# Four-layer cross-attention and experts: query chunks 1 to 3 projected in the prologue of each attention, and a shorter pass for the maxima

## The edit

- Maxima: one matmul over the first 97 rows in every layer. In layer 2 this leaves out the second stack; the order of the products is changed so that the first stack holds the parts (key 0, query 0), (1, 0) and (0, 1). The scores themselves still use all six.
- "den": the sums are fetched by a turn of the whole tile (4 transposes) and a strided read by VectorE, in place of products with a selecting matrix.
- Queries of chunks 1 to 3: GpSimd normalises them, PE turns and projects them between the maxima of the prologue in banks 0 to 3 (one such piece after every third side job, where layer 0's own pieces stood after every fourth), ScalarE takes them out of PSUM, GpSimd splits them. In layers 1 to 3 SyncE stores all six parts before the first rows of maxima.
- The keys of layers 1 and 3 are loaded by the queue of GpSimd, once all have been stored.

```diff
+PRODUCTS = [(0, 0), (1, 0), (0, 1), (2, 0), (1, 1), (0, 2)]
...
-    if first and g < NG - 1:
-        d = g + 1
-        slots[1] = [("turn_x", d, half) for half in range(2)] + slots[1]
-        slots[3] = [("query", d, 0)] + slots[3]
-        slots[4] = [("query", d, 1)] + slots[4]
...
+        def load_keys(eng, L, g):
+
+            dh, nsub, hpg = ATT[L]["dh"], ATT[L]["nsub"], ATT[L]["hpg"]
+            done = s_kt[g] if L in (1, 3) else s_ks[g]
+            for i, (part, _) in enumerate(PRODUCTS):
+                src = k_parts[part].rearrange("(h d) s -> d h s", d=dh)[:, g * hpg:(g + 1) * hpg, :]
+                r, sub = (i, 0) if nsub == 1 else (i % 3, i // 3)
+                eng.dma_start(KS[r * dh:(r + 1) * dh, 4 * g + sub:4 * g + 4:nsub, :], src).then_inc(done, 16)
...
@@ -533,9 +531,14 @@
                     for u in range(4, 8):
                         store_key_parts(u)
                     wait_landed(kd)
-                    load_keys(0, 2)
-                    load_keys(0, 3)
-                store_max_rows(L, 0)
+                    load_keys(sp, 0, 2)
+                    load_keys(sp, 0, 3)
+                    store_max_rows(L, 0)
+                for d in range(1, NQ):
+                    for m in range(2):
+                        store_query_parts(d, m)
+                if L > 0:
+                    store_max_rows(L, 0)
...
@@ -550,12 +553,8 @@
                             if first:
                                 wait_landed(qd)
                             load_queries(L, (it, 3) if g == 0 else (it + 1, g - 1), (g + 3) % 4)
-                        if first and g < NG - 1:
-                            store_query_parts(g + 1, 0)
                         if not (last and g == NG - 1):
                             store_max_rows(L, (g + 1) % NG)
-                        if first and g < NG - 1:
-                            store_query_parts(g + 1, 1)
 
...
@@ -602,10 +601,6 @@
                         load_constant_rows(L + 1)
                     for u in range(8):
                         store_key_parts(u)
-                        if L != 1 and u % 4 == 3:
-                            wait_landed(kd)
-                            load_keys(L + 1, u // 2 - 1)
-                            load_keys(L + 1, u // 2)
 
                 items = f["EA"] if L != 2 else 4
...
+            def normalize_chunk(d):
+                if d > 1:
+                    pool.wait_ge(s_xt, xt.at())
+                for i in range(TPQ):
+                    t = d * TPQ + i
+                    last = pool.tensor_scalar(XNC[:, i, :], X[:, t, :], mv[:, t, 0:1], rstd[:, t:t + 1],
+                                              ALU.subtract, ALU.mult)
+                last.then_inc(s_xp, 1)
+                xt.step()
 
             def link(ins):
...
+                rs.step()
+                pool.wait_ge(s_rs, rs.at())
+                xt.step()
+                pool.wait_ge(s_xt, xt.at())
+                normalize_chunk(1)
                 if L == 0:
                     pool.wait_ge(s_kp, kp.at())
                     for u in range(4, 8):
                         split_keys(u, staged.take("key")[0])
                 pool.wait_ge(s_qp, qp.at())
-                for u in range(6):
+                for d in range(1, NQ):
+                    if d < NQ - 1:
+                        normalize_chunk(d + 1)
                     split_queries()
+                    split_queries()
+                xt.step(NQ)
                 fence(pool, fences)
                 if L < 3:
...
+                if L in (0, 2):
+                    for c in staged.landed["key"]:
+                        pool.wait_ge(c.sem, c.at())
+                    for g in range(NG):
+                        load_keys(pool, L + 1, g)
...
+                act.activation(warm[:], zero_col[:], ACT.Exp)
                 if L == 0:
                     copy_projections(0, 1)
-                for m in range(6):
-                    staged.take("query")
-                act.activation(warm[:], zero_col[:], ACT.Exp)
+                for d in range(1, NQ):
+                    xt.step()
+                    act.wait_ge(s_xt, xt.at())
+                    for half in range(2):
+                        act.activation(xnT[:, half, d * Q:(d + 1) * Q], PS[:, half, :], ACT.Copy).then_inc(s_xtc, 1)
+                    for m in range(2):
+                        qj.step()
+                        act.wait_ge(s_qj, qj.at())
+                        buf, before = staged.take("query")
+                        act.wait_ge(before[0], before[1])
+                        act.activation(QK[buf][:], PS[:, 2 + m, :], ACT.Identity, bias=BQS[:, m:m + 1],
+                                       scale=scale).then_inc(s_qe, 1)
 
...
+            def statistics_ahead():
+                statistics()
+                dve.sem_inc(s_rs, 1)
+
...
-                statistics()
+                statistics_ahead()
                 normalize_chunk(0)
...
-                        dve.reciprocal(RD[:, 0:nd], PS[:, bank, 0:nd]).then_inc(s_sf, 1)
+                        sums = PS[:, bank, :].rearrange("p (a w) -> p a w", w=pw)[:, :, dh]
+                        dve.reciprocal(RD[:, 0:nd], sums).then_inc(s_sf, 1)
                         dve.wait_ge(s_sf, sf.at())
                         dve.sem_inc(s_rd, 1)
-                    elif job[0] == "turn_x":
-                        _, d, half = job
-                        dve.tensor_copy(xnT[:, half, d * Q:(d + 1) * Q], PS[:, bank, :]).then_inc(s_sf, 1)
-                    elif job[0] == "query":
-                        _, d, m = job
-                        buf, before = staged.take("query")
-                        dve.wait_ge(before[0], before[1])
-                        dve.tensor_scalar(QK[buf][:], PS[:, bank, :], scale, BQS[:, m:m + 1],
-                                          ALU.mult, ALU.add).then_inc(s_sf, 1)
-                        dve.wait_ge(s_sf, sf.at())
-                        dve.sem_inc(s_qe, 1)
                     elif job[0] == "spread":
                         g = job[1]
...
-                        if first and g < NG - 1:
-                            normalize_chunk(g + 1)
...
@@ -1773,13 +1793,12 @@
 
                 ksc.step({0: 4 * 16, 1: 16, 2: 4 * 16, 3: 16}[L])
                 pe.wait_ge(s_ksc, ksc.at())
+                ks = ks_queues[L % 2]
                 for g in range(NG):
...
@@ -1819,29 +1833,17 @@
                     if job[0] == "max":
                         _, g, u, c = job
                         j, qt = u // TPQ, u % TPQ
-                        for sub in range(nsub):
-                            rows = 97 if sub == 0 else 96
-                            s = slot_of(j) + sub
-                            ks0 = (g * hpg + j) * nsub + sub
-                            last = mm(PS[:, bank, 0:CK[c]], QS[g][0:rows, s, qt * P:(qt + 1) * P],
-                                      KS[0:rows, ks0, CKO[c]:CKO[c] + CK[c]], start=sub == 0, stop=sub == nsub - 1)
+                        last = mm(PS[:, bank, 0:CK[c]], QS[g][0:97, slot_of(j), qt * P:(qt + 1) * P],
+                                  KS[0:97, (g * hpg + j) * nsub, CKO[c]:CKO[c] + CK[c]], start=True, stop=True)
                     elif job[0] == "turn":
                         last = pe.transpose(PS[0:units, bank, 0:P], MX[job[1] % 2][:, 0:units], ident[:])
                     elif job[0] == "den":
                         for i in range(TPQ):
-                            last = mm(PS[:, bank, i * hpg:(i + 1) * hpg], OS[job[1] % 2][:, i * P:(i + 1) * P],
-                                      sel[:, 0:hpg], start=True, stop=True)
+                            last = pe.transpose(PS[:, bank, i * P:(i + 1) * P], OS[job[1] % 2][:, i * P:(i + 1) * P], ident[:])
                     elif job[0] == "spread":
                         for i in range(TPQ):
                             last = pe.transpose(PS[:, bank, i * P:(i + 1) * P], RDX[:, i * P:(i + 1) * P], ident[:])
                         ot.step()
-                    elif job[0] == "turn_x":
-                        half = job[2]
-                        for i in range(TPQ):
-                            last = pe.transpose(PS[:, bank, i * P:(i + 1) * P], XNC[:, i, half * P:(half + 1) * P], ident[:])
-                        turned[0] = sf.n
-                    elif job[0] == "query":
-                        last = project_query(bank, job[1], job[2])
                     else:
                         i = job[1]
                         for g in range(NG):
@@ -1881,18 +1883,44 @@
                         used[0] += 1
                         last.then_inc(s_pv, 1)
 
+                def turn_ahead(d):
+                    if d == 1 and L == 0:
+                        pe.wait_ge(s_kc, kc.at())
+                    xp.step()
+                    pe.wait_ge(s_xp, xp.at())
+                    for half in range(2):
+                        for i in range(TPQ):
```

(58 more changed lines are left out.)

## The program it belongs to

```python
def _layernorm(x, axis=-1, eps=1e-05):
    m = jnp.mean(x, axis=axis, keepdims=True)
    v = jnp.var(x, axis=axis, keepdims=True)
    return (x - m) / jnp.sqrt(v + eps)
...
        q = x @ Wq.T + bq
        k = y @ Wk.T + bk
        v = y @ Wv.T + bv
...
        scores = jnp.einsum('bhqd,bhkd->bhqk', q, k) / math.sqrt(D_HEAD)
        attn = jax.nn.softmax(scores, axis=-1)
        out = jnp.einsum('bhqk,bhkd->bhqd', attn, v)
...
    x = x + _L2_xattn_ref(_layernorm(x, axis=-1), ctx_768, L2_xattn_Wq, ...)
    x = x + _L2_ffn_ref(_layernorm(x, axis=-1), L2_ffn_Wg, L2_ffn_bg, L2_ffn_We, L2_ffn_be)
```

## Baseline

| | before |
|---|---|
| median of 3 runs | 4466.54 us (4457.54 to 4476.59) |
| the profiled execution | 4481.04 us, span 4479.3 us |
| PE busy | 4004.6 us (89%) |
| VectorE busy | 2650.2 us (59%) |
| ScalarE busy | 1937.9 us (43%) |
| GpSimd busy | 322.4 us (7%) |
| mean granted TensorE clock | 0.926 of full speed |

### One profiled run, no edit

One profiled execution on the slowest core, in us unless ns is written; L12 is line 12 of the kernel. 1 busy time (PEld: TensorE's weight loads), 2 busy tenths in 40 slices (PEclk: granted clock), 3 DMA queues, 4 the chain that ended last, 5 costly groups with the idle time before them and its releaser, 6 DMA issues. The chain is left out here.

```text
span 4479.3 us, 60914 instructions
## 1 busy us (share of the span) xinstructions
PE 4004.6 (89%) x19174; PEld 1813.1 (40%) x19175; DVE 2650.2 (59%) x5801; ACT 1937.9 (43%) x2306; POOL 322.4 (7%) x588
## 2 busy tenths in 40 slices
PE   5999999799899999948993999998889999996894
PEld 2333333566333333335662343443532333333563
DVE  5888785445788888532224555443258887874122
ACT  1567667222166766712331334333103666763110
POOL 2100000200010000040002100000101000000202
PEclk8999999799699999958996999999697999997997
DMA  6000000400000000052104000000400000001145
GB/s 126 25 16 13 13 9 2 82 19 19 24 26 16 10 13 9 1 198 95 32 29 104 26 15 12 12 8 19 66 20 27 20 11 13 10 4 67 61 143 106
DMA packets 131861, 170.58 MB, mean 38 GB/s; under 512 B 30840, under 2 KB 111936, under 8 KB 129539
## 3 DMA queue, kind: packets, MB, share of 16 engines
q1 hardware_dynamic: 121986, 136.07, 11.7%
q0 software_dynamic: 9600, 31.04, 2.4%
HBM read 114.12 MB, written 54.66 MB: 38 GB/s over the span
## 5 line engine op out<-in xcount | busy, mean ns | idle before, releaser
L1257 DVE TENSOR_REDUCE mx<-ps 128x1 f32<-128x400 f32 (+1 forms) x3584 | 1809.0, 565 | 491.1 <-PE ps L1826 482.5
L986 ACT ACTIVATE probs<-ps,zero_col 128x1024 f32<-128x1024 f32 (+1 forms) x1040 | 1113.3, 1111 | 889.5 <-PE ps L1863 889.4
L1826 PE MATMUL ps<-k_stack,q_stack 97*128 97x400 bf16 (+3 forms) x4096 | 1219.5, 347 | 74.5 <-issue 34.8
L1863 PE MATMUL ps<-q_stack,k_stack 100*128 100x512 bf16 (+2 forms) x3328 | 1081.6, 382 | 4.0 <-ACT probs L986 4.0
L1877 PE MATMUL ps<-probs,v 128*32 128x512 f32 (+2 forms) x5824 | 891.9, 607 | 0.2 <-ACT probs L986 0.2
L1826 PEld LDWEIGHTS ps<-k_stack,q_stack 97*128 97x128 bf16 (+1 forms) x4096 | 343.9, 98 | 1173.7 <-DVE mx L1257 712.3
L986 ACT ACTIVATE probs<-ps,mask_col 128x1024 f32<-128x1024 f32 (+1 forms) x416 | 441.0, 1110 | 259.6 <-PE ps L1863 259.6
L1863 PEld LDWEIGHTS ps<-q_stack,k_stack 100*128 100x128 bf16 (+2 forms) x3328 | 324.7, 100 | 315.7 <-ACT probs L986 55.8
L1532 DVE SCALAR_TENSOR_TENSOR x_res<-ps,comb,x_res 128x256 f32<-128x256 f32 x336 | 148.3, 482 | 175.7 <-PE ps L2027 168.6
L1877 PEld LDWEIGHTS ps<-probs,v 128*32 128x32 f32 (+2 forms) x5824 | 140.0, 111 | 228.4 <-issue 220.2
L2027 PE MATMUL ps<-w_down_s,h_t_s 128*128 128x256 f32 x640 | 149.5, 381 | 4.3 <-ACT h_t_s L1088 4.1
(11 more groups left out here) (250 smaller groups left out, 2823.9 us busy)
## 6 DMA issues: line engine op xcount, KB each, us to landing
q_stack<-q_parts SPq DMA_DIRECT2D x384, 64.0 KB, 2.2
k_stack<-k_parts SPq DMA_DIRECT2D x96, 200.1 KB
q_parts<-qk_part SPq DMA_DIRECT2D x32, 384.0 KB, 2.5
w_up<-in_up SPq DMA_DIRECT2D x17, 704.0 KB, 4.3
x_place<-zeros POOLq DMA_DIRECT2D x2, 5120.0 KB, 28.6
k_parts<-qk_part SPq DMA_DIRECT2D x24, 384.0 KB, 3.2
w_all<-in_up SPq DMA_DIRECT2D x5, 1024.0 KB, 21.4
w_all<-in_down SPq DMA_DIRECT2D x5, 1024.0 KB, 23.6
```

What stands on the lines that cost most here:

```text
L986: act.activation(PR[pair[0] % 4][0:r, :, :], PS[0:r, 2 * b:2 * b + 2, :], ACT.Exp, bias=mask_col[0:r, k:k + 1] if L == 3 else zero_col[0:r ...
L1257: ins = dve.reduce_max(MX4[g % 2][:, u, c:c + 1], PS[:, bank, 0:CK[c]], AX.X)
L1826: last = mm(PS[:, bank, 0:CK[c]], QS[g][0:rows, s, qt * P:(qt + 1) * P], KS[0:rows, ks0, CKO[c]:CKO[c] + CK[c]], start=sub == 0, stop=sub ...
L1863: last = mm(PS[0:r, b + i, :], KS[0:rows, (g * hpg + jj) * nsub + sub, k * P:k * P + r], QS[g][0:rows, slot_of(jj) + sub, :], start=sub == ...
```

## Timing with the edit

The edit saved 3.1% of the run time.

| | before | after |
|---|---|---|
| median of 4 runs | 4463.3 us (4457.54 to 4476.59) | 4325.32 us (4323.56 to 4325.98) |
| ratio | | 0.9686, 95% interval 0.9663 to 0.9709 |
| span of the profiled execution | 4479.3 us | 4323.8 us |
| PE busy | 4004.6 us | 3868.5 us |
| VectorE, ScalarE, GpSimd busy | 2650.2, 1937.9, 322.4 us | 2605.4, 1964.8, 402.9 us |

The kernel became 138 us faster, 3.1%. The profiled execution of before was a long one of its kind (4481.04 us against the median of 4463.3), so its difference to the one after, 155.5 us, is 17.5 us larger than that of the medians.

A forecast was written before the change was run, and what follows sets the result against it. The prediction took PE to bound the groups of an attention. It summed 4466 - 82 (maxima) - 22 (den) - 58 (queries out of chunk 0) + 55 (prologues) = 4361 us, leaned to 4358 us, range 4322 to 4390 us.

The forecast's parts named there:

- layer 2's shorter pass for the maxima: Layer 2's attention groups: some 468 of 512 removed matmuls lie there, 0.175 us of PE's queue each, about 82 us less.
- "den" by transposes: In 64 attention groups, PE's records drop from 0.95 to 0.60 us, 0.35 us each, 22 us less.
- The key loads cost nothing: Expert stage: the moved key loads have the whole stage to run in and cost nothing.
- The move of the queries is about neutral: Chunk 0's groups lose 14.5 us a layer, 58 us in all; the prologues take 55 us back.
- The price in the prologues: Moved query pieces delay VectorE in the prologues: 5, 20, 18 and 12 us in layers 0 to 3, 55 us.
- GpSimd's splits: Layer 2's prologue: rows of maxima wait for GpSimd's six splits, part of the 18 us estimated there.
- The strongest way to the other side: Prologues serialise, 45 us a layer, and scores to exponentials hold layer 2's groups: about 4496 us; slower 0.02.
- a last 70 us: Last term in the sum for the other side: 4466 - 22 - 58 + 180 - 70 = about 4496 us.

## Review

### Why the prediction was right in direction and range, and short by 30 us

The prediction said 4358 us, 108 us less than before; measured were 4325 us, 138 us less, 3 us inside the range's lower end (4322 us). The terms of the maxima and of "den" came out in sign and size; the key loads, put at nothing, and the move of the queries, put at 3 us, gave more. Each experiment was timed beside the kernel before, which took 4470.27 us there (4474.75 us for the one on "den"); what a part is worth is the difference of the ratios to it, and such a difference is uncertain by some 14 us.

- **The main cause is layer 2's shorter pass for the maxima, and it was sized rightly.** PE bounds the groups of an attention (before, 398.26 of 400 us busy in layer 2), and 468 of the removed matmuls lie in groups, each worth 0.175 us of queue time: 82 us. With the second matmul put back alone the kernel took 4410.68 us, 79 us more than the changed kernel by the ratios, and layer 2's attention 690.4 instead of 612.0 us. At the 0.34 us that a record of them lasts the term would have been about 160 us; the records are 0.33 us long or more and follow one another every 0.175 us, so their durations overlap. It is the count times the mean duration that promises twice the gain, as the prediction said; the busy time that the profile's page prints for these matmuls counts an overlap once and fell by 108.5 us (1219.5 to 1111.0), still more than the 79 us. The page "Perfetto Trace Analysis" of the Trainium skill ("Identifying the Most-Contended Engine") warns that matmul busy time is not a good measure of how close a kernel is to the roofline, as pipelined instructions look smaller in the trace. Busy time misleads here too, but these records look larger than their share of the queue, and the measurement decides.
- **"den" by transposes: right.** 22 us were forecast from records of 0.95 and 0.60 us. With the selecting matrix put back a plain group of layer 1 took 38.99 instead of 38.59 us and one of layer 2 32.67 instead of 32.32, 25 us over 64 groups, and the kernel 20 us more by the timed runs.
- **"The key loads cost nothing" missed a gain of 21 us.** They cost nothing, but before the change they did. SyncE loaded the first half of the next layer's keys while the other half was still to be stored; before a store behind those loads had landed, ScalarE waited 22.2 us for its buffer in layer 0's expert stage and 19.8 us in layer 2's, and PE waited behind it. Loaded after the last store, ScalarE waits 4.7 us there at most. With the early loads put back the kernel took 4351.97 us, 21 us more by the ratios, and layer 2's expert stage 214.0 us instead of 197.6; SyncE spent 6.1 us issuing the twelve loads, and the stores behind them landed 16.0 us after their issue instead of 2.9. With late loads on SyncE's queue instead of GpSimd's it took 4328.64 us, level with the changed kernel within the uncertainty: the order of transfers is the cause, not the queue. "DMA: Bandwidth & Descriptors" of the Trainium skill ("Issuing engines are not separate DMA queues") has it that DMAs of all issuing engines run on the same 16 DMA engines and interleave; these two runs agree.
- **"The move of the queries is about neutral" was too low on what it frees.** The forecast took 1.82 us for a projection inside a group, the time for which it holds PE, and 58 us for all pieces. In the trace of before a block with a projection lasts 5.30 us and a plain one 2.83, so a projection costs 2.47 us: VectorE takes it out of PSUM in 0.75 us before it comes to the maxima of that block, PE runs ahead of VectorE on three banks only, and the 0.65 us go in waits between the two. With the three other parts alone, the queries left where they were, the kernel took 4353.2 us, 20 us more by the ratios, and chunk 0's groups were 72.3 us longer in all than in the changed kernel. By layers that is 20.8, 20.8, 10.9 and 19.8 us where 14.5 each were forecast: too low in the layers with 64 maxima in a group, too high in layer 2, which has 32. That PE waits on VectorE behind a projection is read from the spacing of its records, of which the profile marks 0.16 us at one matmul as a wait for VectorE, and was not tried by itself, and why layer 2 freed less than forecast stays open.
- **The price in the prologues was right in sum by luck, and wrong in its parts.** 55 us were forecast, 57.5 us measured: 9.6, 14.4, 17.7 and 15.8 us in layers 0 to 3, where 5, 20, 18 and 12 stood. The 20 us of layer 1 were estimated from a prologue at half clock. With the pieces the granted clock of that stretch rose from 0.50 to 0.70; of its six projections five ran at full clock, 1.71 to 1.82 us each, and one in part at half, 2.15 us. With the queries left in the groups it stayed at 0.50. Against this stands a wait that was not in the sum: PE waits for GpSimd's third normalised chunk, 4.58 us in layer 1 and 4.90 us in layer 2, 16.0 us over the four layers. The prediction named GpSimd's splits as what layer 2's rows of maxima would wait for. That wait did not come, as its first scores begin 10.0 us after the turn of the maxima, before 9.0 us; but the splits of chunk 1 kept GpSimd from the third chunk.
- **The strongest way to the other side did not come.** Layer 2's groups were not held by the exponentials: PE is busy for 32.33 of a group's 32.33 us, ScalarE for 15.49. The prologues grew by 57.5 us and not by the 180 us of that case.
- **Two slips in the sums.** The prediction's terms, 4466 - 82 - 22 - 58 + 55, give 4359 us and not 4361, which changes nothing in the forecast. Its case for the other side takes off a last 70 us that no row or sentence accounts for; without them it would stand at 4566 us.

The waits of PE in the changed kernel that bear on this (total in us, times, longest):

```profile
PE ps L1893 <- POOL xn_chunk L733: 16.0, 4, 4.9
PE ps L1783 <- ACT xn_t L989: 4.2, 11, 0.7
PE ps L2040 <- DMA w_down_s<-in_down: 8.8, 1, 8.8
```

The last number is the longest. L1893 is the turn of a chunk, which waits for GpSimd; L1783 a query projection, which waits for ScalarE's copy of the turned chunk; L2040 the expert's first matmul, whose weights now come behind the keys in layer 0 and cost 8.8 us once.

The terms as measured add up: 79 (maxima) + 20 to 25 (den) + 21 (keys) + 15 to 20 (move) = 135 to 145 us, against 138. The two readings of one term are the timed runs and the stages of the traces, and with 14 us of uncertainty on each timed term so close a fit is in part luck.

### What to carry to other kernels

Price a removed instruction by the distance between starts in the stretch where its engine is full, not by its duration. Price an inserted piece by the whole block with it against the block without it, since the engine that takes its results out has that work on top of its own. When loads of finished data are mixed among stores that free buffers, look at who waits for the stores: here a load moved behind the last store was worth 21 us in stages to which the forecast had given no term. When one engine prepares several pieces for another, look at the order in its own program too: here normalising a chunk stood behind splitting an earlier one, and PE waited for it.

### What the runs showed of the hardware

- The return of the loop over chunks (it holds chunks 1 and 2, so it returns once) costs PE time in the layers 0, 1 and 3. The group in which it falls took 41.2, 47.0 and 45.8 us in the changed kernel, where the group ahead of it took 38.6. In layer 1 PE stopped for 3.85 us with no wait that the profile shows, and then ran at half clock (0.50) for about 10 us, as the records of the weighing tell (1.06 us for eight ahead of the stop, 1.93 behind it, 1.06 again later):

```profile
1535.14 1.06 PE L1879 MATMUL ps<-probs,v 128*32 128x512 f32 x8
1540.06 0.51 PE L1836 MATMUL ps<-k_stack,q_stack 97*128 97x401 bf16 x2 [3.85 <-issue]
...
1542.82 1.93 PE L1879 MATMUL ps<-probs,v 65*32 65x512 f32 x8
...
1552.81 1.06 PE L1879 MATMUL ps<-probs,v 128*32 128x512 f32 x8
```

  In layer 2 the same group had no excess in any run with one matmul for the maxima and the queries moved, 2.0 us with two matmuls, and 5.6 us with one matmul and the queries left in the groups. The sum of the excesses over the four layers was 15.4 us before, 18.2 us in the changed kernel, 18.2 to 22.1 us in the other four kernels with the queries moved, and 28.8 us with one matmul and the queries not moved. In layer 0 alone it was 2.6 us in the changed kernel and 7.1 us with the selecting matrix back, so a few us of it come and go without the move. The stop fits what "Runtime: NRT & Kernel Launch" of the Trainium skill says under "Instruction fetch mechanics", that a taken branch to a place outside the two pages of instructions at hand has to fetch its page by DMA before execution goes on; none of the runs tests this.
- GpSimd takes 4.83 us for the four normalising instructions (128x256 float32 each, 1.22 us apiece), where VectorE's take 0.41 us each: three times as long. "GPSIMD Engine Reference" of the Trainium skill ("Engine selection") has operations with one tensor input at roughly line rate and those with two at about half of VectorE's speed. The two-input subtraction of 128x512 float32 took GpSimd 1.15 us against VectorE's 0.69; for this one with one tensor and two scalars from a column the measurement decides.
- The granted clock of a prologue went with what stood between the maxima. Layer 1's, with PE busy for 42.07 of 48 us at 0.50 before, was granted 0.70 with the turned and projected chunks between the maxima, and 0.50 again with the queries left in the groups. Layer 2's changed twice. The stretch of its maxima, in the kernel before, with one matmul and the queries left in the groups, and in the changed kernel:

```profile
2443.00:2471.00 28.00, 22.27 (x89) 6.66 (x89) 22.66 (x49) 0.00 (x0) 0.00 (x0) 0.85 0.24 70
```

```profile
2434.00:2461.70 27.70, 21.53 (x48) 4.97 (x49) 23.50 (x53) 0.00 (x0) 0.00 (x0) 0.50 0.25 70
```

```profile
2415.00:2459.00 44.00, 29.52 (x93) 13.60 (x93) 23.97 (x48) 7.38 (x12) 30.52 (x32) 0.77 0.29 93
```

  The columns are those of the busy times by stretch above; the granted clock is the third number from the end. Without the second matmul the clock of this stretch fell from 0.85 to 0.50 of full speed, and yet the whole prologue took 47.8 us instead of 49.6: VectorE's maxima set its pace, and PE at half clock kept up.
